# The preparation of a one-block vision transformer in another order: separate means of three weights, the class token's attention on one batch, late tables in the steps

## The edit

The preparation is reordered. The constants are loaded by ScalarE's queue, ahead of the low-rank factors, and the first operations wait for the modes alone. The class token's row is loaded straight into all partitions instead of being spread by TensorE. The feed-forward weight is summed over its eight pieces on VectorE and then over the partitions by one pair of products; keys and values, and queries, have a mean of their own, so there are three. VectorE takes part of the scaling of the low-rank factors; GpSimd takes over the factors from `z`. The class token's attention is computed for one batch of tokens (16 rows, one of the eight parts) and then spread. The units come in another order and in other banks. The tables of the last 32 heads are made 16 at a time in steps 2 to 6, and nine steps instead of five stand outside the loop. The diff, cut to its core:

```diff
-UNITS = [("w", 0), ("w", 1), ("w", 2), ("w", 3), ("w", 4), ("w", 5), ("kv", 0), ("kv", 1), ("w", 6), ("kv", 2),
-         ("kv", 3), ("q", 0), ("q", 1), ("w", 7)]
-BANKS = [0, 1, 2, 3, 0, 1, 2, 0, 3, 1, 2, 0, 1, 3]
+UNITS = [("w", 0), ("w", 1), ("w", 2), ("w", 3), ("w", 4), ("kv", 3), ("w", 5), ("kv", 2), ("kv", 1), ("w", 6),
+         ("kv", 0), ("q", 0), ("q", 1), ("w", 7)]
+BANKS = [0, 1, 2, 0, 1, 2, 0, 1, 2, 3, 0, 2, 1, 3]
...
+        MEANS = [slice(0, L), slice(L, L + 512), slice(L + 512, 2 * L)]
+        MEAN_AT = [slice(0, L), slice(0, 512), slice(512, L)]
...
+                def turn_cls():
+                    wait("qk_evac", 1)
+                    sp.dma_start(cls_scratch.rearrange("i g t d -> t (i g) d"),
+                                 qk[0:16, :].rearrange("p (i d) -> p i d", d=D)).then_inc(s["qk_written"], 16)
+                    wait("qk_written", 16)
+                    sp.dma_start(qkc[:, :, 0, :], cls_scratch.rearrange("i g t d -> (g t) i d")).then_inc(s["qk_in"], 16)
...
                     for i in range(4):
                         ks = slice(2 * i, 2 * i + 2)
                         sp.dma_start(stage[:, ks, :], wt.rearrange("(a k) n -> a k n", k=K)[:, ks, :]).then_inc(wt_in[i], 16)
+                    sp.dma_start(wsum[:, :, GD:], wkv.rearrange("(a k) n -> a k n", k=K)).then_inc(wkv_in, 16)
                     sp.dma_start(part[:, :, :], maps).then_inc(maps_in, 16)
-                    sp.dma_start(wsum[:, :, GD:], wkv.rearrange("(a k) n -> a k n", k=K)).then_inc(wkv_in, 16)
-                    sp.dma_start(clst[:, :], cls.rearrange("(a k) -> a k", k=K)).then_inc(small_in, 16)
+                    for k in range(RING):
+                        load_wq(k)
+                    load_x(1)
+                    sp.dma_start(clst[:, :], cls.rearrange("(a k) -> a k", k=K)).then_inc(cls_in, 16)
+                    sp.dma_start(cls_htok[:, :, :].rearrange("p k a -> p (k a)"), cls_row.partition_broadcast(P)).then_inc(cls_in, 16)
                     sp.dma_start(bq_raw[:, :], bq.partition_broadcast(P)).then_inc(small_in, 16)
+                    for k in range(RING, K):
+                        sp.wait_ge(wq_summed, k - RING + 1)
+                        load_wq(k)
...
-                    pool.wait_ge(small_in, 4 * 16)
-                    by_j = bq_raw[:, :].rearrange("p (n j) -> p n j", j=J)
-                    tt0(qkv_bias[:, 0:GD], by_j[:, :, 0], by_j[:, :, 1], ALU.add)
-                    for j in range(2, J):
-                        tt0(qkv_bias[:, 0:GD], qkv_bias[:, 0:GD], by_j[:, :, j], ALU.add)
+                    sm = lambda i: small[:, i, :]
+                    pool.wait_ge(z_copied, 1)
+                    pool.wait_ge(small_ready, 1)
+                    im = z[:, 1, :]
+                    link0(g.tensor_scalar(sm(3), z[:, 0, :], 1.0, None, ALU.subtract))
+                    tt0(sm(5), sm(3), al, ALU.mult)
+                    tt0(sm(0), im, sm(2), ALU.mult)
+                    tt0(sm(5), sm(5), sm(0), ALU.add)
+                    tt0(fr[:, 0, :], sm(5), sm(4), ALU.mult)
+                    tt0(sm(1), im, al, ALU.mult)
+                    tt0(sm(0), sm(3), sm(2), ALU.mult)
+                    tt0(sm(1), sm(1), sm(0), ALU.subtract)
+                    tt0(fr[:, 1, :], sm(1), sm(4), ALU.mult)
...
                         tt0(q_sum[:, :], q_sum[:, :], wsum[:, k, 0:GD], ALU.add)
                     pool.wait_ge(wq_summed, K)
                     g.tensor_tensor(q_sum[:, :], q_sum[:, :], wsum[:, K - 1, 0:GD], ALU.add).then_inc(q_summed, 1)
-                    pool.wait_ge(v_copied, 1)
-                    pool.wait_ge(f_ready, 2)
-                    pool.wait_ge(base_ready, 2)
-                    amplitudes(first, vv, mag[:, :, 0:8], 0)
                     pool.wait_ge(parts_copied, 2)
...
                     term(1)
                     powers_first(1)
                     powers_second(1)
-                    scale_first(0)
+                    scale_first(0, cls_var1, cls_rs1)
+                    query_bias()
+                    scale_first(1)
                     term(2)
                     powers_first(2)
-                    queries(0)
-                    scale_first(1)
                     powers_second(2)
...
                     act.wait_ge(mean_done, i + 1)
-                    a_.activation(mrow[:, L * i:L * i + L], F[0:N, :], ACT.Copy).then_inc(mean_hi, 1)
+                    a_.activation(mrow[:, MEANS[i]], F[0:N, MEAN_AT[i]], ACT.Copy).then_inc(mean_hi, 1)
...
-                    seed(1)
                     seed(2)
-                    act.wait_ge(args_ready, 1)
-                    a_.activation(arg[:, :, :], arg[:, :, :], ACT.Sin, scale=TWO_PI).then_inc(sines_done, 1)
                     act.wait_ge(z_arg_ready, 1)
                     a_.activation(small[:, 7, :], small[:, 7, :], ACT.Sin, scale=TWO_PI).then_inc(sines_done, 1)
                     mean_high(0)
-                    seed(3)
+                    act.wait_ge(args_ready, 1)
+                    a_.activation(arg[:, :, :], arg[:, :, :], ACT.Sin, scale=TWO_PI).then_inc(sines_done, 1)
                     high(0)
                     high(1)
-                    seed(4)
+                    seed(3)
                     high(2)
-                    seed(5)
-                    high(3)
-                    seed(6)
                     act.wait_ge(mapped, 1)
                     a_.activation(z[:, :, :], F[:, 512:512 + 2 * H].rearrange("p (i n) -> p i n", i=2), ACT.Copy).then_inc(z_copied, 1)
                     a_.activation(vv[:, :, :, :], F[:, 0:512].rearrange("p (i h b) -> p i h b", i=2, h=HEAD), ACT.Copy).then_inc(v_copied, 1)
+                    seed(4)
+                    seed(5)
+                    mean_high(1)
+                    high(3)
+                    seed(6)
                     high(4)
+                    high(5)
                     seed(7)
...
                 def start():
                     setup()
-                    h_by_token(0, cls_htok)
+                    h_transposed(1, 1)
+                    seed(13)
+                    h_by_token(1, htok[1])
+                    cls_keys()
+                    cls_values()
+                    cls_exponential()
+                    keys(1)
                     high(13)
-                    h_transposed(1, 1)
-                    h_by_token(1, htok[1])
-                    late_waves()
-                    keys(0)
-                    values(0)
-                    exponential(0)
-                    act.wait_ge(late_base, 2)
                     h_transposed(2, 0)
                     h_by_token(2, htok[0])
-                    keys(1)
                     values(1)
                     exponential(1)
                     attended_hi(1, 1)
...
                     if attend:
                         attended_hi(i, u)
-                    if one_of(i, 2, 3):
-                        late_parts(i - 2)
+                    if one_of(i, 3, 5):
+                        late_waves((i - 3) // 2)
+                    if one_of(i, 4, 6):
+                        late_parts((i - 4) // 2)
...
-                    for k in range(K):
-                        m = mm(HT[:, P * k:P * k + P], of_token(clst, k), ident, start=True, stop=True)
-                    m.then_inc(s["trans_done"], 1)
...
+                def cls_scores():
+                    pe.wait_ge(s["qb_ready"], 1)
+                    pe.wait_ge(s["kb_ready"], 1)
+                    pe.wait_ge(s["whole_done"], 1)
+                    mm(T[:, 0:P], QA[:, 0, :, :].rearrange("p r d -> p (r d)"),
+                       KB[:, 0, :, :].rearrange("p s e -> p (s e)"), start=True, stop=True).then_inc(s["s_done"], 1)
...
-                        pe.wait_ge(ksum_ready, i + 1)
-                        for o in range(2):
-                            m = mm(F[:, 512 * o:512 * o + 512], ones[:, :], ksum[:, i, 512 * o:512 * o + 512], start=(i == 0), stop=(i == 1))
+                    pe.wait_ge(ksum_ready, 1)
+                    for o in range(2):
+                        m = mm(F[:, 512 * o:512 * o + 512], ones[:, :], ksum[:, 0, 512 * o:512 * o + 512], start=True, stop=True)
                     m.then_inc(mean_done, 1)
                     expert(2)
                     for n in range(3):
                         less_mean(n)
-                    whole(3)
-                    whole(4)
                     pe.wait_ge(maps_in, 16)
                     pe.wait_ge(base_ready, 3)
-                    pe.wait_ge(unit_lo, 4)
                     to_parts(3, arg[:, :, Z_V:], 0)
                     to_parts(4, arg[:, :, Z_V:], 256)
                     to_parts(1, small[:, 7, :], 512)
                     to_parts(2, small[:, 7, :], 512 + H).then_inc(mapped, 1)
-                    whole(5)
+                    whole(3)
                     pe.wait_ge(v_copied, 1)
                     pe.wait_ge(z_copied, 1)
                     pe.wait_ge(kv_summed, 1)
```

(226 more changed lines are left out.)

186 lines of the change are left out of this document (99 added, 87 removed).

## The program it belongs to

```python
h = _L0_tok_ref(L0_tok_A_abslog, L0_tok_A_phase, x, 1024)     # (32, 64, 1024), from 64 modes per head
h = jnp.concatenate([jnp.broadcast_to(cls_tok, (h.shape[0], 1, h.shape[2])), h], axis=1)
h = h + _L0_attn_ref(_layernorm(h, axis=-1), Wq, bq, Wk, bk, Wv, bv)
h = h + _L0_ffn_ref(_layernorm(h, axis=-1), W, bias, A, Bf, coeffs, scales)

# _L0_tok_ref
A = jnp.exp(A_abslog + 1j * A_phase)
dtA = jnp.log(A)
Cc = Cc * (A - 1.0) / dtA                  # Cc = x as complex numbers
K = jnp.exp(dtA[:, :, None] * t)           # t = 0 .. 1023
K = 2.0 * jnp.einsum('chn,hnl->chl', Cc, K).real

# _L0_attn_ref: D = 32 query heads' width; attention runs within each token,
# over the D axis, between 32 heads of q and 8 of k and v, each repeated 4 times
q = jnp.einsum('bse,edh->bsdh', x, Wq) + bq            # Wq (1024, 32, 32)
k = jnp.repeat(jnp.einsum('bse,edh->bsdh', x, Wk) + bk, 4, axis=-1)
v = jnp.repeat(jnp.einsum('bse,edh->bsdh', x, Wv) + bv, 4, axis=-1)
attn = softmax(jnp.einsum('bsdh,bseh->bsde', q, k) / sqrt(D))
out = jnp.einsum('bsde,bseh->bsdh', attn, v)

# _L0_ffn_ref
out = jnp.einsum('bsd,od->bso', x, W) + bias
upd = jnp.einsum('ebsr,eor,e->bso', jnp.einsum('bsd,erd->ebsr', x, A), Bf, coeffs * scales)
```

## The kernel as it stood

| what | value |
|---|---|
| time, median of 3 runs | 580.11 us (579.45 to 580.81) |
| the profiled execution's own time | 573.73 us |
| its span | 571.9 us |
| mean granted TensorE clock in it | 0.953 |
| TensorE matmuls busy | 516.9 us (90%), x4700 |
| VectorE busy | 413.7 us (72%), x530 |
| ScalarE busy | 219.9 us (38%), x290 |
| GpSimd busy | 218.5 us (38%), x172 |
| DMA | 34.38 MB in 51948 packets |

### Profiler output for the unedited kernel

The page is one execution under the profiler, slowest core; times in us unless marked ns, Lnnn a source line. Parts: engine busy times, 40 slices in busy tenths (PEclk is TensorE's granted clock), DMA queues, the critical chain, the costliest instruction groups (busy, mean ns, idle before and its releaser), DMA issues.

```text
span 571.9 us, 11920 instructions
## 1 busy us (share of the span) xinstructions
PE 516.9 (90%) x4700; PEld 471.0 (82%) x4700; DVE 413.7 (72%) x530; ACT 219.9 (38%) x290; POOL 218.5 (38%) x172
## 2 busy tenths in 40 slices
PE   2859679688789996999999999999999999999996
PEld 1324338577789995999999999999999999999996
DVE  3998555968777773778787777777787877776653
ACT  2524371545422532252534425252525334252400
POOL 0273302333352736171625435270716354350302
PEclk9978779779799998999999999999999999999998
DMA  8944000110202120303121212203031212112011
GB/s 337 395 148 140 1 1 9 38 28 21 48 23 55 40 53 0 70 17 75 29 63 39 46 37 46 55 28 69 14 73 28 64 37 46 37 38 56 19 39 46
DMA packets 51948, 34.38 MB, mean 60 GB/s; under 512 B 37552, under 2 KB 46256, under 8 KB 51408
## 3 DMA queue, kind: packets, MB, share of 16 engines
q1 hardware_dynamic: 51376, 31.89, 20.9%
q10 hardware_dynamic: 544, 2.10, 0.9%
HBM read 21.00 MB, written 12.98 MB: 59 GB/s over the span
## 4 chain that ended last, share of the span: by engine, by line
PE 77%; DVE 12%; DMA 4%; POOL 3%; ACT 2%; issue 1%; SPq 0%; DVEq 0%; ACTq 0%; POOLq 0%
PE F L715 29%; PE Q L715 24%; PE T L780 5%; PE T L733 5%; PE F L831 2%; PE HT L747 2%; PE F L792 2%; DMA qk_scratch<-qk 1%; DMA cst<-in_const 1%; PE F L803 1%; PE T L805 1%; PE F L853 1%; DMA qkc<-qk_scratch 1%; DVE ksum L1126 1%; DVE late_turns L1126 1%
## 5 line engine op out<-in xcount | busy, mean ns | idle before, releaser
L715 PE MATMUL F<-fh,hh 128*128 128x256 f32 x512 | 105.6, 288 | 0.0
L715 PE MATMUL F<-fl,hh 128*128 128x256 f32 x512 | 102.6, 282 | 0.0
L456 POOL TENSOR_TENSOR QA<-qkc,cst 128x1024 f32<-128x1024 f32 x17 | 41.8, 2457 | 140.9 <-DMA qkc<-qk_scratch 140.9
L715 PE MATMUL Q<-wh,hh 128*128 128x256 f32 x384 | 90.2, 301 | 2.6 <-DVE qk L1024 2.6
L715 PE MATMUL Q<-wl,hh 128*128 128x256 f32 x384 | 84.1, 285 | 0.0
L715 PEld LDWEIGHTS F<-fh,hh 128*128 128x128 f32 x512 | 79.0, 190 | 1.5
L715 PEld LDWEIGHTS F<-fl,hh 128*128 128x128 f32 x512 | 79.2, 190 | 0.0
L559 ACT ACTIVATE hh<-hw 128x512 fp32r<-128x512 f32 x32 | 20.2, 633 | 134.0 <-DVE hw L1078 132.5
L715 PE MATMUL F<-fh,hl 128*128 128x256 f32 x512 | 68.4, 286 | 0.0
L715 PEld LDWEIGHTS Q<-wh,hh 128*128 128x128 f32 x384 | 64.9, 193 | 3.9 <-issue 2.8
L715 PEld LDWEIGHTS Q<-wl,hh 128*128 128x128 f32 x384 | 65.0, 193 | 0.4
(11 more groups left out here) (219 smaller groups left out, 904.1 us busy)
## 6 DMA issues: line engine op xcount, KB each, us to landing
out_rows<-E SPq DMA_DIRECT2D x64, 128.0 KB, 2.1
qk_scratch<-qk SPq DMA_DIRECT2D x17, 256.0 KB, 3.2
qkc<-qk_scratch SPq DMA_DIRECT2D x17, 256.0 KB, 2.7
stage<-in_wt SPq DMA_DIRECT2D x4, 1024.0 KB, 11.3
ring<-in_wq SPq DMA_DIRECT2D x8, 512.0 KB, 7.4
wsum<-in_wkv SPq DMA_DIRECT2D x1, 2048.0 KB, 19.5
xc<-in_x SPq DMA_DIRECT2D x32, 64.0 KB, 2.4
lora_a<-in_fa ACTq DMA_DIRECT2D x1, 1024.0 KB, 5.1
```

What stands on the lines that cost most here:

```text
L456: g.tensor_tensor(QA[:, :, :, :], qkc[:, 0, :, :].unsqueeze(2).to_broadcast([P, B, R, D]), mask_q.unsqueeze(1).unsqueeze(3).to_broadcast([ ...
L715: m = mm(dst[:, at:at + 256], take(t, k), a[:, k, cols.start + at:cols.start + at + 256], start=(n == 0 and at == 0), stop=(n == 3 * K - 1 ...
```

## Measured

The kernel now needs 1.1% less time.

| kernel | median us | range us | ratio to before, 95% interval |
|---|---|---|---|
| before | 580.26 | 579.45 to 580.81 | |
| after | 573.30 | 570.84 to 574.36 | 0.9887 [0.9853, 0.9921] |

The change makes the kernel 1.1% faster, 7.0 us, where 17 us were forecast; the time lies above the range of 553 to 572 us. The profiled execution of before had taken 573.73 us, some 6 us less than the timed ones, and that of after 573.24, so the two spans (571.9 and 571.4 us) look alike. Second profiles of both, further down, lie 7.9 us apart; the trace is read here for where the time lies, and the size of the gain goes by the medians.

What follows compares the result with a forecast made beforehand. TensorE was taken as already full in the second half, so gains lay in the preparation, up to about 164 us, where it idles. 580.1 - 22 gained + 5 given back = 563 us, range 553 to 572.

Steps and rivals of the forecast that it cites:

- The preparation gains 22 us: Preparation, up to about 164 us: four terms of 3, 3, 3.8 and 10 us, plus 2 us from smaller waits.
- 3 us from early z-argument operations: Start: eight small operations, about 1.3 us each, hold mean_high(0) until 36 us; moving them early gains 3 us.
- 3 us from separate means, in the stretch from 55 to 92 us: Separate means and z work on GpSimd loosen this stretch; 3 us of an expert product's 12.1 us seed wait goes.
- 3.8 us for the class token's broadcast by TensorE: Preparation: TensorE's broadcast of the class token, 3.78 us on the chain, disappears.
- 10 us where the late tables and the class token's scores stood in series: Chain from 98.33 to 119.69 us: tables move to the steps, one batch of scores is left; 10 us gained.
- 5 us given back: Steps 2 and 4: late_args_of adds about 5 us of VectorE work against 8 us slack; with new start waits, 5 us lost.
- The way to no gain: Strict engine orders stall units some 15 us, tables delay steps by 5 us each: 583 us; chance of slower 0.04.

## Looking back

### Why the prediction was right in its direction and wrong in its size

The main cause of the measured outcome: the reordered preparation brings the third group's hidden state 16 to 21 us forward, and the tables of the last 32 heads, now made inside the steps, give back 13 to 15 us of it. Two traces of each kernel show it: group 3 begins at 148.1 and 144.4 us after, at 164.1 and 165.5 before; the five intervals behind it take 156.0 and 155.9 us after, 140.9 and 142.9 before. So 0.9 us are left at group 8 in the first pair of traces and 8.1 us in the second; the medians, 7.0 us apart, lie between them and decide. With the late tables left out of both kernels, what remains of the reordering is worth 8.75 us of time.

**The preparation gains 22 us: the total roughly right, 16.1 in the first pair of traces and 21.1 in the second.** With the late tables left out of both kernels, group 3 comes 10.6 us earlier and the time is 8.75 us lower, 558.4 against 549.6 us. The other part is the late tables' leaving the start, where they had cost the kernel before 7.0 to 8.4 us; the two parts add up to the gain within about 2 us. Its terms were:

- *3 us from early z-argument operations,* eight small ones of VectorE that held back the high and low parts of the first mean row, mean_high(0) and mean_low(0). This failed. They do run at 0.2 us each at 11.8 us instead of up to 1.3 at 28 us, and mean_high(0) begins at 33.5 us instead of 37.1. But mean_low(0) is held by VectorE's own list: the low-rank factors' sum and scaling, a seventh addition of the feed-forward weight and six other small operations now stand in front of it too. It ends at 41.3 and 40.9 us in the two profiles, where it had ended at 40.0 and 40.9. The list of VectorE is one series without a pause from 7 to 40 us, and moving work inside such a series gained nothing here. TensorE also waits 8.5 us (6.6 in the second profile) for the sum over all eight pieces, for which it had waited 0.9 us at most. What did lengthen the series was GpSimd working beside it: with GpSimd's sum of keys and values held back until mean_low(0) is done, that end fell by 6.7 to 7.2 us and the time by 5.6 us, from 572.2 to 566.6.
- *3 us from separate means, in the stretch from 55 to 92 us.* The wait that was named, 12.1 us of an expert product for its seed, was misread: it ends at 17.1 us and has nothing to do with the means. It fell to 8.1 us because ScalarE no longer scales the low-rank factors (2.4 us, from 13.7 us on) ahead of that seed: VectorE does, and the seed begins at 11.9 us, when its weights are loaded, instead of 16.0. In the stretch itself the kernel before waited 2.4 us for the row of the second mean and 3.4 us for a seed, and the kernel after has neither wait; it has one of 4.8 us for GpSimd's part of group 1's operands. What the separate means are worth alone was not tried.
- *3.8 us for the class token's broadcast by TensorE.* The products are gone. What that is worth alone was not measured.
- *10 us where the late tables and the class token's scores stood in series.* TensorE is busy 17.9 of 20 us from 100 to 120 us, where it had been busy 13.1, while VectorE falls from 18.8 to 7.1. The late tables' share is the 7.0 to 8.4 us above; the rest was not tried alone.

**5 us given back: the step that failed.** The term was the delay that the tables add to the steps, with new waits in the start, and the steps lost 13 to 15 us. The late tables cost the kernel after 23.0 us of the five intervals in the trace. In the kernel before they cost 8.0 and 10.0 us of the same intervals in its two traces, most of it where VectorE waits 7.2 us for GpSimd's late amplitudes ahead of the maximum of group 4's scores:

```profile
221.94 1.23 DVE L1037 TENSOR_REDUCE mx<-T 128x32 f32<-128x1024 f32 x1 [7.19 <-POOL u L384]
```

So the steps lost two and a half to three times the 5 us forecast. With 15 in place of 5 the sum makes 580.1 - 22 + 15 = 573.1 us, beside 573.3 measured; that it fits so closely is luck in part, since the 22 us were measured only as 16 to 21. By the times, the late tables cost the kernel before 18.4 us (558.4 us without them, 576.8 with them) and the kernel after some 21 us, by its ratio to the kernel before: moving them gained nothing on balance (about 2 us lost, within the scatter of the medians), and what made the kernel faster is the rest of the reordering. The 23.0 us of the kernel after, interval by interval beside the same kernel without these tables, are 7.9, 3.6, 7.8, 2.5 and 1.2 us. The error has these parts:

- *Slack was counted per step, and order matters within it.* A group takes 26 us, of which VectorE had some 8 free, and the estimated 5 us of late_args_of, VectorE's eight operations for the arguments of 16 heads, seemed to fit. But it stands ahead of the maximum of the next scores, which h_transposed waits for, and TensorE stood idle for 7.9 us in step 2 and 6.5 in step 4, where the call is repeated. Moving the first of the two calls to a place in the start where VectorE was idle took the kernel to 564.75 us and the interval from 35.9 to 29.0 us.
- *The operations were priced as if alone.* The work estimated at 5 us took 9.9 us in step 2; with the price of each where no operation of GpSimd stood beside it, the eight make 5.1 us. The forecast took them for seven operations of up to 1.64 us on 32 heads; the kernel before has eight there, of up to 2.81 us, 11.5 us together, so even its own trace gave 5.8 us for 16 heads. In the idle place of the start, operations that had taken 1.8, 2.8 and 2.3 us took 0.7 each; GpSimd worked beside them in step 2 and not there.
- *The clock after a pause was not counted.* After 7.9 us of idling, the granted clock was 0.50 and TensorE's next eight products took 3.75 us, where they take 1.73 us at 1.00. With the 16 products behind them that is 3.0 us behind the first pause, and 2.0 behind the second (3.70 us for the eight). With the first pause gone, the interval behind it fell from 29.8 to 26.8 us.
- *ScalarE's part was not counted, and is small.* late_waves loads the sine's table, takes the sine, loads the exponential's table and takes the exponential in front of the next group's keys, 3.9 us, and the chain of waits passes through them:

```profile
202.45 1.28 ACT L707
...
203.74 0.63 ACT late_arg L707
...
204.39 1.28 ACT L709
...
206.32 0.41 ACT KB L574
```

  That a piece lies on the chain does not make it dear. The same 3.9 us stay in the kernel with the first call moved, whose interval there is 26.8 us, 0.6 over the undisturbed 26.2. The Trainium skill gives about 1283 ns for a table load, and a further drain of about 1380 ns, on the page "ScalarE: Activation LUTs", section "What ACT_TABLE_LOAD costs". The trace agrees with the 1.28 us; of the drain nothing is seen behind the load, where the sine starts after 0.01 us.

The two mappings of late parts on TensorE, 1.3 us each, lie in the third and the fifth interval and fill what is left of those; both kernels have them.

**The way to no gain half happened:** the forecast named it as tables that delay each of two steps by 5 us together with units that stall some 15 us, for 583 us. The steps did lose those 10 us and more; the units did not stall, and the preparation kept its gain. The range of 553 to 572 us left no room for steps that alone give back 15 us.

**The profile that the sum was read from** was one of the quicker executions of before: 573.7 us, where the timed ones took 579.5 to 580.8. On its own it makes the change look like 0.5 us. A second pair of profiles, 577.0 against 569.1 us, is 7.9 us apart, near the 7.0 of the medians; here the execution of after was the quickest of its five. Single profiles of one kernel differ by 3 to 4 us here, as much as half the change, and almost all of it before group 3 in the kernel after.

### What to carry to other kernels

Free time of an engine per step is no place to put work: find which wait ends last behind the spot in its list, and price the work with the neighbours that run beside it there. Here the same eight operations opened a pause of 7.9 us on TensorE and cost 3 us of low clock when they stood ahead of the scores' maximum, and about 2 us in a pause of VectorE in the start. Moving work off a busy start also moves its cost: ask what it cost there and what it will cost in its new place. In a preparation where one engine's list is a single series, look first for what slows that series, and hold it back, before moving pieces within it.

### What the runs showed of the hardware

An addition on VectorE of two 128x1024 float operands in SBUF took 1.23 us with GpSimd idle and 2.17 us beside GpSimd's additions, and a small operation on 128x64 that takes 0.19 us took 1.26 us beside them. GpSimd pays as well, 10.4 us for five additions instead of 7.0. Holding GpSimd back until mean_low(0) was done made each engine's operations shorter: kv_sum had ended at 38.5 us and now ends at 44.4, yet the kernel became 5.6 us faster. Waiting was cheaper here than overlapping.
